# Splitting the transposed probabilities in two halves per tile, and preparing x over three steps, in a graph-attention kernel

## The diff under test

ACT's high part and VectorE's rest of the transposed probabilities are each issued as two instructions of 512 columns (one PSUM bank), with a semaphore count for each half; TensorE signals after four transposes and waits for half a rest before each four. The preparation of half of x is spread: the transposes and the first activation in one step, the first rest on VectorE and the second activation in the next, the second rest in the step after. From the second prepared graph on, the first half begins one step earlier than before and the second half one step earlier too; for the first prepared graph they begin at steps 0 and 2.

```diff
 ROW_SLOTS = 3
 Q = 4
 Y_SLOTS = 3 * Q
+PREP_FIRST = (0, 2)
+PREP = (-1, 2)
 PE_MASKED = 0
 PLAIN = 3
 
...
         pair_landed = [sem(f"pair_landed{k}") for k in range(2)]
         prepT_ready = sem("prepT_ready")
         prep_high_ready = sem("prep_high_ready")
+        prep_rest_ready = sem("prep_rest_ready")
+        prep_scaled_ready = sem("prep_scaled_ready")
         hT_ready = sem("hT_ready")
         first_adj_loaded = [sem(f"first_adj_loaded{k}") for k in range(2)]
         first_high_ready = sem("first_high_ready")
...
                 last = pe.transpose(prep_place(h)[:, s * P:(s + 1) * P], x_raw[:, b % X_SLOTS, Q * k + s, 0:D], ident[:, :])
             last.then_inc(prepT_ready, 1)
 
+        def prep_step(h):
+
+            b, k = h // 2, h % 2
+            return T * (b - 1) + (PREP_FIRST[k] if b == 1 else PREP[k])
+
         def prepare_high(act, h):
 
-            b, k = h // 2, h % 2
-            half = slice(k * BANK, (k + 1) * BANK)
+            b, half = h // 2, slice(h % 2 * BANK, (h % 2 + 1) * BANK)
             act.wait_ge(prepT_ready, h + 1)
-            act.activation(hT[:, b % 2, 0, half], prep_place(h), ACT.Copy, scale=X_SCALE)
-            act.activation(hT[:, b % 2, 2, half], prep_place(h), ACT.Copy, scale=a_factor[:, 0:1]).then_inc(prep_high_ready, 1)
+            act.activation(hT[:, b % 2, 0, half], ps_prep[:, :], ACT.Copy, scale=X_SCALE).then_inc(prep_high_ready, 1)
 
         def prepare_rest(dve, h):
 
-            b, k = h // 2, h % 2
-            half = slice(k * BANK, (k + 1) * BANK)
+            b, half = h // 2, slice(h % 2 * BANK, (h % 2 + 1) * BANK)
             dve.wait_ge(prep_high_ready, h - 1)
-            dve.scalar_tensor_tensor(hT[:, b % 2, 1, half], prep_place(h), X_SCALE, hT[:, b % 2, 0, half],
-                                     op0=ALU.mult, op1=ALU.subtract)
-            dve.scalar_tensor_tensor(hT[:, b % 2, 3, half], prep_place(h), a_factor[:, 0:1], hT[:, b % 2, 2, half],
+            dve.scalar_tensor_tensor(hT[:, b % 2, 1, half], ps_prep[:, :], X_SCALE, hT[:, b % 2, 0, half],
+                                     op0=ALU.mult, op1=ALU.subtract).then_inc(prep_rest_ready, 1)
+
+        def prepare_scaled(act, h):
+
+            b, half = h // 2, slice(h % 2 * BANK, (h % 2 + 1) * BANK)
+            act.wait_ge(prep_rest_ready, h - 1)
+            act.activation(hT[:, b % 2, 2, half], ps_prep[:, :], ACT.Copy, scale=a_factor[:, 0:1]).then_inc(prep_scaled_ready, 1)
+
+        def prepare_scaled_rest(dve, h):
+
+            b, half = h // 2, slice(h % 2 * BANK, (h % 2 + 1) * BANK)
+            dve.wait_ge(prep_scaled_ready, h - 1)
+            dve.scalar_tensor_tensor(hT[:, b % 2, 3, half], ps_prep[:, :], a_factor[:, 0:1], hT[:, b % 2, 2, half],
                                      op0=ALU.mult, op1=ALU.subtract).then_inc(hT_ready, 1)
 
         def first_part(first, end):
...
             act.wait_ge(scores_ready, g + 1)
             if g >= ROW_SLOTS:
 
-                act.wait_ge(pT_ready, g - ROW_SLOTS + 1)
+                act.wait_ge(pT_ready, 2 * (g - ROW_SLOTS) + 2)
             act.activation(probs[:, g % ROW_SLOTS, :], neg_scores[:, g % ROW_SLOTS, :], ACT.Exp, bias=row_min[:, g:g + 1],
                            scale=-1.0).then_inc(probs_ready, 1)
 
...
             if g == 0:
 
                 pe.wait_ge(hT_ready, 2)
-            else:
-                pe.wait_ge(lo_ready, g)
             for j in range(T):
+                if g >= 1 and j % Q == 0:
+
+                    pe.wait_ge(lo_ready, 2 * (g - 1) + j // Q + 1)
                 last = pe.transpose(ps_trans[:, j, :], probs[:, g % ROW_SLOTS, j * P:(j + 1) * P], ident[:, :])
-            last.then_inc(pT_ready, 1)
+                if j % Q == Q - 1:
+                    last.then_inc(pT_ready, 1)
 
         def split_high(act, g):
 
-            act.wait_ge(pT_ready, g + 1)
             if g >= 2:
 
                 act.wait_ge(pv_ready, g - 1)
-            act.activation(pT_hi[:, g % 2, :], ps_trans[:, :, :].rearrange("p t d -> p (t d)"), ACT.Copy,
-                           scale=P_SCALE).then_inc(hi_ready, 1)
+            for k in range(2):
+                half = slice(k * BANK, (k + 1) * BANK)
+                act.wait_ge(pT_ready, 2 * g + k + 1)
+                act.activation(pT_hi[:, g % 2, half], ps_trans[:, k * Q:(k + 1) * Q, :].rearrange("p t d -> p (t d)"),
+                               ACT.Copy, scale=P_SCALE).then_inc(hi_ready, 1)
 
         def split_rest(dve, g):
 
-            dve.wait_ge(hi_ready, g + 1)
-            dve.scalar_tensor_tensor(pT_lo[:, g % 2, :], ps_trans[:, :, :].rearrange("p t d -> p (t d)"), P_SCALE,
-                                     pT_hi[:, g % 2, :], op0=ALU.mult, op1=ALU.subtract).then_inc(lo_ready, 1)
+            for k in range(2):
+                half = slice(k * BANK, (k + 1) * BANK)
+                dve.wait_ge(hi_ready, 2 * g + k + 1)
+                dve.scalar_tensor_tensor(pT_lo[:, g % 2, half],
+                                         ps_trans[:, k * Q:(k + 1) * Q, :].rearrange("p t d -> p (t d)"), P_SCALE,
+                                         pT_hi[:, g % 2, half], op0=ALU.mult, op1=ALU.subtract).then_inc(lo_ready, 1)
 
         def last_transposes(pe, g):
 
...
                     pe.wait_ge(pair_landed[b % 2], 32 * ((b + 1) // 2))
             place = gather_place(g)
             if g < G - 2:
-                pe.wait_ge(lo_ready, g + 1)
+                pe.wait_ge(lo_ready, 2 * g + 2)
             if g >= G - 2:
 
                 pe.wait_ge(y_ready, g - 1)
...
             transposes(pe, 0)
             pe.wait_ge(ones_ready, 1)
             for g in range(G):
-                b, t = g // T, g % T
-                if t in (0, 3) and b + 1 < B:
-                    prepare_transposes(pe, 2 * b + 2 + t // 3)
+                for h in range(2, 2 * B):
+                    if g == prep_step(h):
+                        prepare_transposes(pe, h)
                 if g + 3 < G:
                     edges(pe, g + 3)
                 if g + 1 < G - 2:
...
             split_high(act, 0)
             exponentials(act, 1)
             for g in range(G):
-                b, t = g // T, g % T
-                if t in (0, 3) and b + 1 < B:
-                    prepare_high(act, 2 * b + 2 + t // 3)
+                for h in range(2, 2 * B):
+                    if g == prep_step(h):
+                        prepare_high(act, h)
+                    if g == prep_step(h) + 1:
+                        prepare_scaled(act, h)
                 if g + 3 < G:
                     slope(act, g + 3)
                 if g + 1 < G - 2:
...
             merge(dve, 0)
             merge(dve, 1)
             for g in range(G):
-                b, t = g // T, g % T
-                if t in (1, 4) and b + 1 < B:
-                    prepare_rest(dve, 2 * b + 2 + t // 4)
+                for h in range(2, 2 * B):
+                    if g == prep_step(h) + 1:
+                        prepare_rest(dve, h)
+                    if g == prep_step(h) + 2:
+                        prepare_scaled_rest(dve, h)
                 if g < G - 2:
                     split_rest(dve, g)
                 else:
```

## What the kernel has to compute

```python
def _edge_scores(h, a_k):
    e = jnp.einsum('bid,bjd->bij', h * a_k[:, 0], h)
    return jax.nn.leaky_relu(e, negative_slope=0.2)
scores = jnp.where(adj == 1, _edge_scores(h, a_0), -9e15)
...
alpha = jax.nn.softmax(scores, axis=-1)
gnn = jnp.einsum('bij,bjd->bid', alpha, h)      # h = x, (8, 1024, 128)
return _layernorm(x + gnn, axis=-1)
```

## Baseline

| | before |
|---|---|
| median of 3 runs | 257.19 us (257.19 to 258.75) |
| profiled execution, its own time | 258.83 us |
| its span | 257.0 us |
| PE busy | 245.6 us (96%) |
| ACT busy | 233.8 us (91%) |
| DVE busy | 222.2 us (86%) |
| POOL busy | 219.2 us (85%) |
| granted TensorE clock, as a share of full speed | 0.997 |
| DVE idle before the rest of the transposed probabilities (62 times) | 21.2 us |
| chain that ended last, by engine | PE 57%, DVE 16%, ACT 16% |

### One profiled run, no edit

One profiled execution on the slowest core, in us unless ns is written; L12 is line 12 of the kernel. 1 busy time (PEld: TensorE's weight loads), 2 busy tenths in 40 slices (PEclk: granted clock), 3 DMA queues, 4 the chain that ended last, 5 costly groups with the idle time before them and its releaser, 6 DMA issues.

```text
span 257.0 us, 6800 instructions
## 1 busy us (share of the span) xinstructions
PE 245.6 (96%) x2520; PEld 188.7 (73%) x2520; DVE 222.2 (86%) x466; ACT 233.8 (91%) x291; POOL 219.2 (85%) x190
## 2 busy tenths in 40 slices
PE   7979999999999999999999999999999999999982
PEld 3447777867877877778778778878777787788782
DVE  0458998998989899899989989898998999888986
ACT  3589988999999999999999999999999999999893
POOL 2937799899899988989988998999889899999723
PEclk9999999999999999999999999999999999999998
DMA  6996454947486766949468684956569454920104
GB/s 188 378 357 234 153 165 139 200 161 231 131 222 197 194 180 200 222 128 268 165 191 191 193 250 114 240 182 208 170 199 238 127 179 158 186 61 3 42 5 122
DMA packets 41713, 46.06 MB, mean 179 GB/s; under 512 B 16976, under 2 KB 33360, under 8 KB 41680
## 3 DMA queue, kind: packets, MB, share of 16 engines
q1 hardware_dynamic: 40864, 45.03, 61.0%
q10 hardware_dynamic: 816, 0.59, 0.7%
HBM read 37.75 MB, written 4.19 MB: 163 GB/s over the span
## 4 chain that ended last, share of the span: by engine, by line
PE 57%; DVE 16%; ACT 16%; issue 6%; DMA 2%; POOL 1%; POOLq 0%; SPq 0%; ACTq 0%; DVEq 0%
PE ps_edge L474 19%; PE ps_trans L531 18%; DVE pT_lo L546 7%; ACT pT_hi L540 7%; PE ps_out L602 6%; PE ps_out L599 6%; PE ps_out L601 6%; ACT probs L519 4%; DVE neg_scores L509 3%; ACT sloped L497 2%; DMA x_raw<-in_x 2%; DVE hT L379 1%; DVE hT L381 1%; ACT hT L371 1%; PE ps_out L756 1%
## 5 line engine op out<-in xcount | busy, mean ns | idle before, releaser
L455 POOL TENSOR_TENSOR sloped<-sloped,mask 128x1024 f32<-128x1024 f32 x60 | 128.1, 2136 | 19.8 <-ACT sloped L497 18.6
L546 DVE SCALAR_TENSOR_TENSOR pT_lo<-ps_trans,pT_hi 128x1024 f16<-128x1024 f32 x62 | 75.9, 1224 | 21.2 <-ACT pT_hi L540 19.4
L474 PE MATMUL ps_edge<-hT 128*128 128x512 f16 x384 | 93.3, 379 | 0.7 <-DVE row_min L509 0.7
L599 PE MATMUL ps_out<-x_pair,pT_hi 128*128 128x129 f16 x496 | 87.1, 220 | 0.0
L602 PE MATMUL ps_out<-x_pair,pT_lo 128*128 128x129 f16 x496 | 87.1, 220 | 0.0
L601 PE MATMUL ps_out<-x_pair,pT_hi 128*128 128x128 f16 x496 | 87.0, 219 | 0.0
L509 DVE CUSTOM_DVE_ANT_0 neg_scores<-ps_edge,sloped 128x1024 f32<-128x1024 f32 x64 | 77.7, 1214 | 3.8 <-ACT sloped L497 3.2
L497 ACT ACTIVATE sloped<-ps_edge 128x1024 f32<-128x1024 f32 x64 | 66.1, 1033 | 11.0 <-PE ps_edge L474 6.1
L519 ACT ACTIVATE probs<-neg_scores,row_min 128x1024 f32<-128x1024 f32 x64 | 73.8, 1154 | 0.1
L531 PEld LDWEIGHTS ps_trans<-ident,probs 128*128 128x128 f32 x496 | 54.4, 141 | 22.5 <-ACT probs L519 19.6
L531 PE MATMUL ps_trans<-ident,probs 128*128 128x128 f32 x496 | 65.1, 274 | 3.4 <-DVE pT_lo L546 3.4
(11 more groups left out here) (65 smaller groups left out, 130.8 us busy)
## 6 DMA issues: line engine op xcount, KB each, us to landing
adj_in<-in_adj SPq DMA_DIRECT2D x63, 512.0 KB, 3.8
out<-y_out SPq DMA_DIRECT2D x15, 256.0 KB, 4.3
x_raw<-in_x SPq DMA_DIRECT2D x7, 512.0 KB, 5.7
x_raw<-in_x ACTq DMA_DIRECT2D x1, 256.0 KB, 3.6
x_raw<-in_x SPq DMA_DIRECT2D x1, 256.0 KB, 4.8
adj_in<-in_adj ACTq DMA_DIRECT2D x1, 256.0 KB, 4.6
adj_in<-in_adj SPq DMA_DIRECT2D x1, 256.0 KB, 4.9
x_pair<-hT SPq DMA_TRANSPOSE x14, 4.4
```

The costliest lines, as they stand in the source:

```text
L455: pool.tensor_tensor(sloped[:, g % 2, c:N], sloped[:, g % 2, c:N], mask[:, g % MASK_SLOTS, c:N], ALU.add).then_inc(masked_ready, 1)
L474: last = pe.matmul(z[:, c:c + BANK], hT[:, b % 2, kind, rows], hT[:, b % 2, m, c:c + BANK], start=start, stop=stop)
L546: dve.scalar_tensor_tensor(pT_lo[:, g % 2, :], ps_trans[:, :, :].rearrange("p t d -> p (t d)"), P_SCALE, pT_hi[:, g % 2, :], op0=ALU.mult, ...
L599: pe.matmul(place[:, 0:D + 1], pT_hi[:, g % 2, pj], x_pair[:, b % 2, j, D:2 * D + 1], start=(j == 0), stop=False)
```

## On the chip

Faster: a run takes 1.0% less time than it did.

The changed kernel takes 254.76 us (median of 20 runs, 254.48 to 256.83) against 257.23 us before (20 runs, 257.05 to 259.26): a ratio of 0.990, 95% interval 0.988 to 0.992.

What follows compares the result with a forecast made beforehand. TensorE was taken to bound plain steps and ACT preparing ones; a preparing pair falls from 7.84 to 7.63 us, 0.21 us in each of 14 pairs, 2.9 to 3.6 us. Forecast 254.0 us, range 252.3 to 257.3 us.

Steps and rivals of the forecast that it cites:

- Parting ACT's preparation gains 2.9 to 3.6 us: Where x is prepared, spreading ACT's two activations over two steps saves 0.21 to 0.26 us per pair, 2.9 to 3.6.
- ACT's own sum: On ACT, a preparing step and the next need 2 x 3.23 + 1.05 + 0.12 = 7.63 us afterwards.
- The halves gain nothing, since plain steps are TensorE's: In plain steps, earlier starts of rest and transposes gain nothing, as TensorE already sets the pace at 3.56 us.
- VectorE has idle time for its extra work: On VectorE, the extra instruction fits into idle time; no size given.
- The slower side: On ACT, a half costs 0.16 us latency plus another 0.18 us wait per tile; about 262 us, chance 0.10.

## Review

### Why the prediction was right, and where its reasons were not

**The cause of the 2.7 us.** The change has two parts: the halves (high part and rest of the transposed probabilities, each issued as two instructions) and the spread (the preparation of x over three steps). In the loop, from the first to the last exponentials, the halves alone gained 0.9 us, the spread alone lost 1.2 us, and the full change gained 2.7 us (230.59 to 227.87 us; all four runs had a plain copy in place of the one that turns x). Before, ACT was late in each preparing step, VectorE's rest ended late, and TensorE's transposes waited for it (12 times, 2.4 us between 30 and 236 us). They also lost their overlap with the scores: behind a preparing step 3.88 us passed from transposes to transposes, against 3.55 in a plain one. With the halves this wait is gone: in the full change the rest ends earlier, and with the halves alone the transposes begin on half of it in one of two preparing pairs. With the halves alone the chain is already TensorE's to 89%, from 57%, and with both parts to 90%.

Two smaller delays took the place of that wait with the halves alone. The exponentials end only when the scores do, so the transposes lose their overlap (12 times); and the scores start 0.17 us late (12 times), behind a merge on VectorE that stands right behind a 128x4 instruction, and this one lasted until GpSimd's mask was done (0.48 or 0.79 us instead of 0.15). With both parts the first delay stays (12 times), and the second is left in one of two preparing pairs (6 times). That is what the spread added in the steady part: eight tiles fell from 29.86 to 29.63 us. Whether it did so through ACT's shorter step, or only by moving VectorE's small instructions against the mask, is not shown.

**Parting ACT's preparation gains 2.9 to 3.6 us: too high, and alone of the wrong sign.** The prediction put the whole gain there. Alone it cost 1.2 us; with a small instruction of VectorE left out (the one for eps, below) it gained 1.1 us. With both parts 0.26 us in eight tiles were gained, 0.13 us for each preparing pair where 0.21 to 0.26 us had been forecast; without the eps instruction it was 0.23 us (29.91 to 29.45 us in eight tiles). ACT's own sum was good: it forecast 7.63 us for a pair of steps, and one of two pairs took 3.78 + 3.86 = 7.64 us between exponentials. The other took 3.97 + 3.86 = 7.83 us, and its first step was as long as the one that TensorE had needed for a preparing step before (3.97 us from transposes to transposes). That 254.0 us had been forecast and 254.76 us were measured is in part luck: 14 pairs at 0.13 us are 1.9 us, and the rest came from the ends of the loop: the first six tiles, with two of the 14 pairs, gained 0.71 us, and the last six, with none, 0.28 us.

**The halves gain nothing, since plain steps are TensorE's: this step failed.** Plain steps did gain little, from 3.55 to 3.52 us, but the halves act behind preparing steps, where the transposes waited for the rest. The prediction took such a step for a plain one: ACT's high parts at 121.86 and 125.42 us, 3.56 us apart, with a wait of 0.18 us for the transposes. Those transposes had themselves waited for VectorE (TensorE's timeline before):

```profile
124.31 1.06 PE L531 MATMUL ps_trans<-ident,probs 128*128 128x128 f32 x8 [0.19 <-DVE pT_lo L546]
```

Added to the spread, the halves were worth 3.9 us of loop (231.80 to 227.87 us), and 2.8 us where the eps instruction is left out of both. In the full change the way from the start of the high part to the end of the rest is 1.94 us instead of 2.31, and with the transposes made to wait for the whole rest the kernel kept its 227.85 us, so the earlier end is what counts there. Whether ACT's or VectorE's split carries this was not tried separately.

**VectorE has idle time for its extra work: this step failed in its timing.** Its share of idle time was enough, but its small instructions moved against GpSimd's. Once in four tiles VectorE computes eps on 128x4 elements; it takes 0.15 us, or up to 0.91 us when GpSimd's mask instruction is running. Before, it met the mask in one of two preparing pairs (0.56 us) without cost. The spread alone meets it in both (0.56 and 0.74 us), the full change in one (timeline after):

```profile
120.95 1.04 POOL L460 TENSOR_SCALAR mask<-adj_in 128x1024 bf16<-128x1024 int32 x1
...
121.09 0.91 DVE L654 SCALAR_TENSOR_TENSOR eps_part<-y 128x4 f32<-128x4 f32 x1
...
121.92 1.21 DVE L526 CUSTOM_DVE_ANT_0 neg_scores<-ps_edge,sloped 128x1024 f32<-128x1024 f32 x1
```

The merge of the scores behind it is late, and TensorE's scores at 123.29 us, 1.46 us in the chain instead of 1.29, wait for its buffer. Left out, that instruction gives 1.1 us of loop in the changed kernel, 2.3 us in the spread alone, and nothing in the kernel before (230.59 and 230.58 us). This is why the spread alone lost, and the largest single piece known of what the change left on the table.

**The slower side did not come about.** It asked for 0.16 us more on ACT for each tile and a wait of 0.18 us; the extra instruction cost ACT 0.04 us (0.95 us from the start of the high part to the exponentials instead of 0.91).

### What to carry to other kernels

Where several engines are nearly full, taking away one wait uncovers the next, so two changes may each be worth little or less than nothing and still gain together; the four combinations have to be timed before either is dropped. An instruction split in two along a chain of engines can pay because the consumer's work begins sooner, even if what follows still waits for both pieces. Moving work in time also moves the small instructions around it: after such a change, look for tiny instructions whose duration has grown, and leave them out once in each combination before its loss or gain is put down to the change itself. And before a step is taken for a plain one, look at what its own waits waited for.

### What the runs showed of the hardware

A 128x4 instruction of VectorE took 0.15 us or up to 0.91 us with the same operands, and the long ones shown here ended within 0.05 us of GpSimd's mask instruction. The Trainium skill, "SBUF — State Buffer", section "Who interferes with whom", says that a VectorE instruction with two inputs in SBUF contends with a GpSimd instruction that reads SBUF, that what they share is locked exclusively, and that the order of issue decides which of the two is held up. The trace agrees: the eps instruction began at 121.09 us, 0.14 us after the mask, and ended at 122.00 us with it (121.99 us). The same section names `tensor_scalar` among the operations that can contend, under conditions on its operands; the form with one input took 0.76 us beside the mask, so it did contend here. VectorE's rests of 1024 columns, with one of their two inputs in PSUM, took 1.21 to 1.23 us all through the kernel before, with GpSimd busy 85% of the time.

TensorE's eight transposes took 1.04 us from first start to last end where they came from running scores without a wait, 1.06 or 1.07 us where they had waited for the rest (before), and 1.09 us where they had waited for the exponentials (after). What such a wait costs beyond its own length is mostly the overlap: without a wait the transposes started 0.16 us before the last product of the scores ended, behind a wait at most 0.03 us before. Together that is about 0.2 us each time.
